# First attention: an output product of 129 columns, its result copied out by ScalarE, and two of sixteen low parts on VectorE

### Which function is being tuned?

```python
Q = (x @ Wq.T + bq).reshape(B, N, H, HD)          # B, N, H, HD = 1, 2048, 16, 64
K = (x @ Wk.T + bk).reshape(B, N, H, HD)
V = (x @ Wv.T + bv).reshape(B, N, H, HD)
scores = jnp.einsum('bnhd,bmhd->bhnm', Q, K)
scores = scores * (SCALE * adaptive_scale)[None, :, None, None] / TEMP
w = jax.nn.softmax(scores, axis=-1)
attn = jnp.einsum('bhnm,bmhd->bnhd', w, V).reshape(B, N, H * HD)
y = x + (attn @ Wo.T + bo)
...
```

### Which lines change?

One product per tile of queries now multiplies the high part with all 129 columns (high values, ones, low values), and the low part goes with 65 columns as before. A tile's result is thus 129 columns wide, with the two parts of the value sum side by side; the four tiles of a round fill two PSUM banks, so that there is one output buffer where there were two. At step 3 of the next round ScalarE copies both banks to `o_done` in SBUF; VectorE takes the reciprocal, adds the two halves and multiplies. TensorE makes no output product at step 4 of a round and two at step 5, and the first product of a round waits for the copy. Of the sixteen low parts of a round, those of units 4 and 13 are made by VectorE, with a semaphore of their own.

```diff
+EMPTIED_AT = 3
+CTX_STEPS = 3
+LOWERS_ON_VECTOR = (4, 13)
+def lowers_before(u, on_vector):
+    rounds, k = divmod(u, NT)
+    vector = rounds * len(LOWERS_ON_VECTOR) + sum(at < k for at in LOWERS_ON_VECTOR)
+    return vector if on_vector else u - vector
+def outputs_at(s):
+    if s < LAG or s % NT == LAG:
+        return []
+    return [s - LAG - 1, s - LAG] if s % NT == LAG + 1 else [s - LAG]
...
+        o_done = some("o_done", TPB * VW)
...
-        O = ps[:, O_BANK:O_BANK + 2, 0:TPB * OW].rearrange("p b (j w) -> p b j w", w=OW)
+        O = ps[:, O_BANK:O_BANK + 2, 0:TPB // 2 * VW].rearrange("p b (j w) -> p b j w", w=VW)
...
             def pv(u):
                 h, k = divmod(u, STEPS)
                 nb, mt = divmod(k, NT)
-                pe.wait_ge(low_done, u + 1)
+                if u % NT in LOWERS_ON_VECTOR:
+                    pe.wait_ge(low_done_vector, lowers_before(u, True) + 1)
+                else:
+                    pe.wait_ge(low_done, lowers_before(u, False) + 1)
                 if mt == 0:
-                    ge(pe, ctx_ready, h * NB + nb - 1)
+                    ge(pe, o_emptied, h * NB + nb)
...
                 for j in range(TPB):
-                    o = O[:, nb % 2, j, :]
-                    pe.matmul(o, buf(prob_high, j), v[:, 0:OW], start=(mt == 0 and j == 0), stop=False,
-                              skip_group_check=True)
-                    pe.matmul(o[:, 0:HD], buf(prob_high, j), v[:, OW:VW], start=False, stop=False, skip_group_check=True)
-                    mm = pe.matmul(o, buf(prob_low, j), v[:, 0:OW], start=False, stop=(mt == NT - 1),
+                    o = O[:, j // 2, j % 2, :]
+                    pe.matmul(o, buf(prob_high, j), v, start=(mt == 0 and j % 2 == 0), stop=False, skip_group_check=True)
+                    mm = pe.matmul(o[:, 0:OW], buf(prob_low, j), v[:, 0:OW], start=False, stop=(mt == NT - 1),
                                    skip_group_check=True)
                 mm.then_inc(pv_done, 1)
...
-                    if h * STEPS + k >= LAG:
-                        pv(h * STEPS + k - LAG)
+                    if h >= 0:
+                        for u in outputs_at(h * STEPS + k):
+                            pv(u)
...
+            def emptied(h, nb):
+                act.wait_ge(pv_done, h * STEPS + (nb + 1) * NT)
+                ge(act, ctx_ready, CTX_STEPS * (h * NB + nb - 1))
+                act.activation(o_done[nb % 2][:, :].rearrange("p (b w) -> p b w", b=2), ps[:, O_BANK:O_BANK + 2, 0:TPB // 2 * VW],
+                               ACT.Copy).then_inc(o_emptied, 1)
...
                         act.activation(blk(prob, u % PBUF), unit_bank(u), ACT.Exp).then_inc(exp_done, 1)
+                        if k % NT == EMPTIED_AT and u >= NT:
+                            emptied(*divmod(u // NT - 1, NB))
...
             for u in range(UNITS):
+                if u % NT in LOWERS_ON_VECTOR:
+                    continue
                 pool.wait_ge(exp_done, u + 1)
...
             def contexts(h, nb):
-                dve.wait_ge(pv_done, h * STEPS + (nb + 1) * NT)
-                done, rz = O[:, nb % 2], o_rz[nb % 2]
-                dve.reciprocal(rz[:, :], done[:, :, HD]).then_inc(o_rz_ready, 1)
+                i = h * NB + nb
+                dve.wait_ge(o_emptied, i + 1)
+                done, rz = o_done[nb % 2][:, :].rearrange("p (j w) -> p j w", w=VW), o_rz[nb % 2]
+                dve.reciprocal(rz[:, :], done[:, :, HD]).then_inc(ctx_ready, 1)
+                dve.tensor_tensor(done[:, :, 0:HD], done[:, :, 0:HD], done[:, :, OW:VW], ALU.add).then_inc(ctx_ready, 1)
...
+            def lower(u):
+                dve.wait_ge(exp_done, u + 1)
+                ge(dve, pv_done, u + 1 - PBUF)
+                dve.tensor_tensor(blk(prob_low, u % PBUF), blk(prob, u % PBUF), blk(prob_high, u % PBUF),
+                                  ALU.subtract).then_inc(low_done_vector, 1)
...
                         weights(h + 3)
+                    if h >= 0 and k % NT in LOWERS_ON_VECTOR:
+                        lower(u)
                     if k % NT == CONTEXTS_AT and u >= NT:
                         contexts(*divmod(u // NT - 1, NB))
```

More of the change, by code:

```diff
@@ L903, in attention_of_first_block @@
         max_mm, max_taken = sem("max_mm"), sem("max_taken")
+        low_done_vector, o_emptied = sem("low_done_vector"), sem("o_emptied")
         scored, exp_done, low_done, pv_done = (sem(n) for n in ("scored", "exp_done", "low_done", "pv_done"))
-        o_rz_ready, ctx_ready = sem("o_rz_ready"), sem("ctx_ready")
+        ctx_ready = sem("ctx_ready")
         block = ctx.enter_context(nc.Block())
@@ L1026, in job @@
                 elif kind == "T":
-                    pe.wait_ge(ctx_ready, (2 * i + 1) * NB + n + 1)
+                    pe.wait_ge(ctx_ready, ((2 * i + 1) * NB + n + 1) * CTX_STEPS)
                     for t in range(TPB):
@@ L1167, in _ @@
                     act.wait_ge(v_low, VALUE_UNITS)
+            emptied(H - 1, NB - 1)
             for what in jobs_of(H).values():
@@ L1194, in contexts @@
             def contexts(h, nb):
-                dve.wait_ge(pv_done, h * STEPS + (nb + 1) * NT)
-                done, rz = O[:, nb % 2], o_rz[nb % 2]
-                dve.reciprocal(rz[:, :], done[:, :, HD]).then_inc(o_rz_ready, 1)
+                i = h * NB + nb
[3 more added lines that the diff above has]
+                dve.tensor_tensor(done[:, :, 0:HD], done[:, :, 0:HD], done[:, :, OW:VW], ALU.add).then_inc(ctx_ready, 1)
                 dst = ctxt[:, :].rearrange("p (t w) -> p t w", w=P)[:, nb * TPB:(nb + 1) * TPB,
                                                                     h % 2 * HD:(h % 2 + 1) * HD]
-                dve.wait_ge(o_rz_ready, h * NB + nb + 1)
+                dve.wait_ge(ctx_ready, CTX_STEPS * i + 2)
                 dve.tensor_tensor(dst, done[:, :, 0:HD], each(rz[:, :], HD), ALU.mult).then_inc(ctx_ready, 1)
+            def lower(u):
[3 more added lines that the diff above has]
+                                  ALU.subtract).then_inc(low_done_vector, 1)
             def job(what):
```

### What does the profiler show before the change?

How to read it: one execution, slowest core, us unless ns; L and a number is a source line. 1 busy time by engine, 2 the same in 40 slices (tenths; PEclk the granted TensorE clock), 3 DMA queues, 4 the chain that set the end, 5 groups by cost and what they waited for, 6 DMA issues and landing times. The chain is left out here.

```text
span 1718.4 us, 46248 instructions
## 1 busy us (share of the span) xinstructions
PE 1442.6 (84%) x18593; PEld 869.5 (51%) x18593; DVE 1014.2 (59%) x1262; ACT 914.5 (53%) x1569; POOL 1327.0 (77%) x1304
## 2 busy tenths in 40 slices
PE   2227962779999999999999999999999999289793
PEld 2216850235555555555555555555555555144582
DVE  4632336667666666666666766666666640688354
ACT  1202323656666666666666666666666566147452
POOL 5463333679999999999999999999999999357054
PEclk7558986989999999999999999999999999589997
DMA  4213021110010101010101001010101000222212
GB/s 140 86 45 84 26 72 37 36 23 22 22 24 17 27 19 27 19 26 20 24 20 26 21 19 27 18 26 19 27 17 25 4 2 2 91 79 72 70 41 97
DMA packets 60966, 64.38 MB, mean 37 GB/s; under 512 B 11723, under 2 KB 54099, under 8 KB 60244
## 3 DMA queue, kind: packets, MB, share of 16 engines
q1 hardware_dynamic: 56150, 51.91, 11.4%
q0 software_dynamic: 4608, 9.51, 1.6%
HBM read 22.37 MB, written 15.88 MB: 22 GB/s over the span
## 5 line engine op out<-in xcount | busy, mean ns | idle before, releaser
L1189 POOL TENSOR_TENSOR prob_low<-prob 128x512 f16<-128x512 f32 x1024 | 1049.8, 1054 | 63.6 <-ACT prob L1149 48.6
L1149 ACT ACTIVATE prob<-ps 128x512 f32<-128x512 f32 x1024 | 605.1, 598 | 397.6 <-PE ps L1067 396.4
L1232 DVE TENSOR_REDUCE top<-ps 128x1 f32<-128x2048 f32 x256 | 586.2, 2290 | 220.3 <-PE ps L1093 220.0
L1010 PEld LDWEIGHTS ps<-values,prob 128*128 128x128 bf16 x4096 | 383.9, 97 | 211.7 <-POOL prob_low L1189 71.9
L1010 PE MATMUL ps<-values,prob 128*128 128x65 f16 x4096 | 485.6, 194 | 2.3 <-POOL prob_low L1189 1.6
L1012 PE MATMUL ps<-values,prob 128*128 128x64 f16 x4096 | 483.1, 195 | 0.0
L1013 PE MATMUL ps<-values,prob_low 128*128 128x65 f16 x4096 | 480.4, 193 | 0.0
L1012 PEld LDWEIGHTS ps<-values,prob 128*128 128x128 bf16 x4096 | 384.9, 98 | 92.3 <-issue 11.1
L1067 PE MATMUL ps<-q_row,k_low 65*128 65x512 f16 x1024 | 391.9, 383 | 0.0
L1066 PE MATMUL ps<-q_stack,k_stack 128*128 128x512 f16 x1024 | 389.3, 380 | 1.3 <-ACT prob L1149 1.2
L1013 PEld LDWEIGHTS ps<-values,prob_low 128*128 128x128 f16 x4096 | 384.2, 99 | 0.0
(11 more groups left out here) (334 smaller groups left out, 1981.9 us busy)
## 6 DMA issues: line engine op xcount, KB each, us to landing
f_rows<-sorted SPq DMA_DIRECT2D x2, 2080.0 KB, 10.8
f_w_raw<-in_f_w SPq DMA_DIRECT2D x8, 512.0 KB, 3.8
q_row<-k_stack SPq DMA_DIRECT2D x64, 64.0 KB, 1.9
q_upper<-k_stack SPq DMA_DIRECT2D x64, 64.0 KB, 2.0
k_low<-q_stack SPq DMA_DIRECT2D x64, 64.0 KB, 2.1
k_stack<-k_stack SPq DMA_DIRECT2D x64, 64.0 KB, 1.9
q_stack<-q_row SPq DMA_DIRECT2D x64, 64.0 KB, 1.9
yT<-in_f_w SPq DMA_DIRECT2D x12, 288.0 KB, 2.8
```

The source lines that it names most:

```text
L1010: pe.matmul(o, buf(prob_high, j), v[:, 0:OW], start=(mt == 0 and j == 0), stop=False, skip_group_check=True)
L1149: act.activation(blk(prob, u % PBUF), unit_bank(u), ACT.Exp).then_inc(exp_done, 1)
L1189: pool.tensor_tensor(blk(prob_low, u % PBUF), blk(prob, u % PBUF), blk(prob_high, u % PBUF), ALU.subtract).then_inc(low_done, 1)
L1232: dve.reduce_max(top[:, at:at + 1], ps[:, M_BANK:M_BANK + NB, :].rearrange("p b w -> p (b w)"), AX_X).then_inc(max_taken, 1)
```

### How long did it take before?

| | |
|---|---|
| device time, median of 3 | 1722.55 us (1720.78 to 1724.65) |
| the profiled execution's own time | 1720.12 us |
| its span in the trace | 1718.4 us |
| TensorE products, busy | 1442.6 us (84%) |
| GpSimd, busy | 1327.0 us (77%) |
| VectorE, busy | 1014.2 us (59%); 263.5 of the 400 us from 500 to 900 us |
| ScalarE, busy | 914.5 us (53%); 254.2 of the same 400 us |
| ScalarE, exponential of a unit (128x512) | 598 ns |
| granted TensorE clock, 500 to 900 us | 1.00 |

### What did the forecast say?

GpSimd and TensorE were taken to share the bound. Per round, 0.46 us from GpSimd's relief plus 0.42 from fewer products, less 0.38 for VectorE and the copy, net 0.5; 64 rounds give 32 us: 1690 us, between 1662 and 1718.

### Did it help?

The kernel now needs 0.98% more time.

The changed kernel takes 1739.43 us (median; 1737.15 to 1740.23) against 1721.66 us of the kernel before on the same chip: a ratio of 1.0098, 95% interval 1.0081 to 1.0116. It is about 1% slower. The profiled execution's span is 1735.3 us against 1718.4.

A forecast was written before the change was run, and what follows sets the result against it.

The forecast's parts named there:

- GpSimd shares the bound: First attention: GpSimd needs 1.056 us of a unit's 1.09 us, TensorE is as near its limit, so both set the pace.
- its relief wins 0.46 us in each round: Two of sixteen low parts leave GpSimd, taking it to 0.92 us per unit; 0.6 of 0.77 us waiting is won.
- 1.056 us: GpSimd's time per unit in the first attention, taken as its need out of the unit's 1.09 us.
- The 17.8 us that TensorE's weight loads waited for GpSimd: Wait between 500 and 900 us, 0.77 us in sixteen units, of which 0.6 was counted as really won.
- Eight products for twelve: TensorE's output products per unit take 0.344 us instead of 0.37: 0.026 us less, 0.42 us per sixteen units.
- The copy of the single buffer: Must finish within two steps, mostly covered by step 5's projection; with VectorE's added load it costs 0.38 us per round.
- The way to the other side: VectorE becomes the bound, TensorE's next maximum waits 0.7 us or more per round beyond gains; about 1740 us; slower: chance 0.12.
- about 85% was forecast: VectorE's load rises from 66% to about 85%, with two low parts at about 1.15 us and an addition.

### Why was the prediction wrong?

The forecast was 1690 us (1662 to 1718) and faster; the kernel takes 1739.43 us against 1721.66, 1.0098 (1.0081 to 1.0116).

**The main cause of the slower time.** Once per head (64 steps, four rounds of 16), VectorE makes a low part (unit 13 of the last round) just ahead of the weights for a later head, and the reduction that TensorE's next maximum waits for comes behind both. In every second head the weights take VectorE about 3 us beside a busy GpSimd (0.6 us in the others, where they begin in a pause of GpSimd), and TensorE then stands 2.94 us at the start of the next head, where it had stood 1.3 us, and in five of seven cases the granted clock falls to its lower level behind the gap. With that one low part of each head back on GpSimd, and all the rest of the change kept, the gap is 1.50 us, the clock does not fall, and the kernel takes 1721.98 us, 0.9999 of the kernel before (0.9990 to 1.0009). So this one operation per head costs 17 us, and the rest of the change comes to nothing. By estimate from the step lengths, about 10 us of it are the longer gaps (seven times 1.44) and 6 the products at the lower clock.

**Why the rest comes to nothing.** Three things were won: the merged products took 0.020 us off a plain unit (0.805 to 0.785) and less off the steps with a maximum, 9.2 us in the steps of heads 0 to 13 that nothing else touched; a gap of 2.05 us in five heads went (10.9 us); and the last two heads won 3.7 us. The new order that the merge forced lost nearly as much. With one output buffer instead of two, the output products of step 4 were put behind the projection of step 5. There they no longer covered the reduction that the projection waits for: steps 4 and 5 became 0.38 us longer in each of 56 rounds, 21.3 us. That this is the move itself is shown by the kernel before with only this move: its steps 4 and 5 cost 20.6 us more and it took 1731.56 us (1.0052), less than that because another gap went. With the outputs of both units of step 5 put ahead of the projection the changed kernel took 1739.29 us, as without it: 11.8 us went to the maximum of step 8, which needs the same bank, and the first output product now waited 0.13 us in a round for ScalarE's copy. The seven other low parts per head on VectorE are not idle: with all sixteen of a round back on GpSimd the changed kernel took 1733.95 us (1.0065), some 11 us more than with one of eight per head taken back, nearly all of it in the last two heads.

**Point by point:**

- *GpSimd shares the bound, and its relief wins 0.46 us in each round (29 us).* This step failed, and it was the largest term. GpSimd was busy 94% of the time because it followed TensorE; a unit without extras took 0.805 us before and still did so with only VectorE's low parts added, and GpSimd's slower pace was made up in the longer steps. That pace was misread too: 1.056 us is the mean length of operations whose ends overlap, and a row of ten took 10.01 us, 1.00 each. The 17.8 us that TensorE's weight loads waited for GpSimd were not TensorE's loss: the weights are loaded ahead of the product (0.22 us in a plain unit), and the first output product started 0.22 us after the second score product, as long as that product's 512 columns take; of the 660 units where one follows the other directly, 41 had a longer distance in the kernel before, 38 of them in the last head. The low parts alone took the kernel to 1716.85 us (0.9965), 4.6 us where 29 were forecast, and that came from two other places: a gap of 2.05 us in five heads, where VectorE's difference had taken 3.24 us beside GpSimd instead of 0.96, and the last head, with a single maximum, where GpSimd does set the pace (the median step took 0.997 us before). Against these stood 6.5 us at the starts of heads and 3.5 us at step 14.
- *Eight products for twelve win 0.42 us per round.* The mechanism was right; the size was 0.30 at most, since the steps with a maximum gained less than a plain unit. Twelve products take 0.368 us and eight 0.349: a product of 129 columns takes 0.058 us and not the 0.055 worked out from 512 columns.
- *The copy of the single buffer is hidden behind the projection, and with VectorE's growing load costs 0.38 us per round.* The copy was hidden in the changed kernel: it ends some 0.4 us ahead of the projection's start in an ordinary round. But the forecast did not ask what the projection itself waits for: it was read as work to hide behind, while it stood at the end of a chain over its own bank that the moved products had covered. This alone costs those 0.38 us; VectorE's part came on top.
- *The way to the other side: reductions pushed back by VectorE's low parts, 0.7 us or more in each round, about 1740 us.* The time is right and the engine in part, but that the number fits is chance: VectorE's loss is not 0.7 us in each round but 15.8 us in all at the start of every second head and 3.4 us at step 14 of the rounds, and the larger loss, 21.3 us, is that of the moved products, which the kernel before with the move alone shows without any low part on VectorE. VectorE's share of busy time rose from 66% to 79% of the stretch (about 85% was forecast; its low parts took 0.82 us on the mean and not 1.15) and did not tell where.

**What stays open.** The parts do not add up exactly: with the low parts alone moved, the gap at the start of most of these heads is 1.9 us and not 2.94, and one small operation of VectorE there takes 0.15 us in one kernel and 0.99 in the other, though it starts close behind a boundary of two GpSimd operations in both. Why VectorE gets in after one operation of GpSimd in some places and after three or more in others was not settled, and neither was why the clock falls behind some gaps and not behind others of the same length (five of seven). How the moved products alone took away the 2.05 us gap is not shown.

### What carries over to other kernels?

A wait of the weight load is a loss only where the distance between the products grows; look at the starts of two products in a row before counting such a wait as time to be won, and look for the pace in the steps, since an engine at 94% may only be following. Before work is moved away from a place, ask what it covered there: here 0.37 us of output products hid the end of a reduction, and the next user of the bank paid for it in each of 56 rounds. And place added work on a helper engine by the order in which it stands, not by its share of busy time: one operation of 1.24 us ahead of 3 us of rare preparation cost 17 us, while the seven others in each head won some 11 us where they stood.

### What did the runs show of the hardware?

- VectorE operations with two operands in SBUF waited for GpSimd operations that read SBUF. An addition that takes 1.14 us on the mean took 8.91 us while GpSimd ran ten low parts without a pause, a difference of 0.96 us took 3.24 us, and an operation on one column took 0.99 us or 0.15. The Trainium skill says in "SBUF — State Buffer", section "Who interferes with whom", that a VectorE instruction with two SBUF inputs contends with a GpSimd instruction that reads SBUF. The traces agree. The same section of the Trainium skill calls the shared pair of ports an exclusive lock. Here the waiting went on over eight low parts that started after the addition had, 1.00 us apart, so that in this place a gapless row of them shut VectorE out for as long as it lasted. The copy to SBUF has a price here as well: the last multiplication of a round took 0.42 us beside GpSimd in the kernel before, with one operand in PSUM, and 1.15 us beside GpSimd with both in SBUF, in the kernel with all low parts on GpSimd.
- TensorE's clock fell behind short gaps: five of seven gaps of 2.94 us were followed by a stretch at the lower level, where 512 columns take 0.41 us instead of 0.22, and so was one of the five gaps of 2.05 us in the kernel before; behind the seven gaps of 1.50 us with one low part per head taken back the clock stayed up. The Trainium skill's "TensorE: Matmul & The Clock Gate", section "What's actually happening", has the same two levels, set by how busy the engine has lately been. The trace agrees with the two levels; by estimate the five falls cost the changed kernel 6 us.
